# The whole adjacency mask is added on GpSimd, and the results are made on ScalarE

### Which function is being tuned?

```python
def edge_scores(h, a_k):
    e = einsum('bid,bjd->bij', h * a_k[:, 0], h)
    return leaky_relu(e, negative_slope=0.2)

scores = where(adj == 1, edge_scores(x, a_0), -9e15)     # adj == 2, 3, 4: a_1, a_2, a_3
alpha = softmax(scores, axis=-1)
out = layernorm(x + einsum('bij,bjd->bid', alpha, x))     # over the last axis, eps 1e-5
```

### What does the change do?

`PE_MASKED` goes from 512 to 0: from tile 3 on PE adds no mask and POOL adds it in all 1024 columns. POOL makes no results any more; for every four tiles it computes, after the power, the negated mean and the product of that with the inverse deviation (`shift`). ACT makes the results as scale times y plus shift, seven steps behind their tile; the very last one is still DVE's. The power and the shift stand ahead of the mask's add in POOL's step, and the stores are issued one group of four later.

```diff
-PE_MASKED = 512
+PE_MASKED = 0
...
         def make_mask(pool, g):
...
-            if g >= MASK_SLOTS:
+            if g in range(MASK_SLOTS, MASK_SLOTS + PLAIN):
                 pool.wait_ge(edges_ready, g - MASK_SLOTS + 1)
...
+            product(2, 0, True, False)
+            product(2, 1, False, False)
+            if covered == N:
+                product(3, 0, False, False)
+                last = mask_part(True)
+            else:
+                last = product(3, 0, False, True)
             last.then_inc(edges_ready, 1)
...
+        def shifts(pool, n, g, count):
+            rows = slice(g % Y_SLOTS, g % Y_SLOTS + count)
+            pool.tensor_scalar(neg_mean[:, rows], mean_var[:, rows, 0], -1.0, 1.0, ALU.mult, ALU.mult).then_inc(neg_mean_ready, 1)
+            pool.wait_ge(std_ready, n + 1)
+            pool.wait_ge(neg_mean_ready, n + 1)
+            pool.tensor_tensor(shift[:, rows], neg_mean[:, rows], std_inv[:, rows], ALU.mult).then_inc(shift_ready, 1)
+
+        def normalise(act, n, g):
+            k = g // Q % 2
+            act.wait_ge(shift_ready, n + 1)
+            if g >= 2 * Q:
+                act.wait_ge(out_stored[k], 16 * (g // (2 * Q)))
+            r = g % Y_SLOTS
+            return act.activation(y_out[:, k, g % Q, :], y[:, r, 0:D], ACT.Identity, bias=shift[:, r:r + 1],
+                                  scale=std_inv[:, r:r + 1])
...
         def _(pool):
             for g in range(G):
+                if g % Q == 2 and g >= Q:
+                    inverse_std(pool, g // Q - 1, g - Q - 2, Q)
+                if g % Q == 3 and g >= Q:
+                    shifts(pool, g // Q - 1, g - Q - 3, Q)
                 if g + 3 < G:
                     add_mask(pool, g + 3)
                 if g + 5 < G:
                     make_mask(pool, g + 5)
-                if g % Q == 2 and g >= Q:
-                    inverse_std(pool, g // Q - 1, g - Q - 2, Q)
-                if g >= Q + 2:
-                    done = normalise(pool, (g - 2) // Q - 1, g - Q - 2, 1)
...
             inverse_std(pool, QUADS - 1, G - Q, 3)
-            normalise(pool, QUADS - 1, G - Q, 3).then_inc(out_ready, 1)
+            shifts(pool, QUADS - 1, G - Q, 3)
             inverse_std(pool, QUADS, G - 1, 1)
...
         def _(act):
                 if g + 2 < G:
                     exponentials(act, g + 2)
+                if g >= Q + 3:
+                    done = normalise(act, (g - 3) // Q - 1, g - Q - 3)
+                    if g % Q == 2:
+                        done.then_inc(out_ready, 1)
```

More of the change, by code:

```diff
@@ L130, in gnn_layer @@
         std_inv = sb("std_inv", [P, Y_SLOTS])
+        neg_mean = sb("neg_mean", [P, Y_SLOTS])
+        shift = sb("shift", [P, Y_SLOTS])
         variance = sb("variance", [P, G])
@@ L175, in gnn_layer @@
         std_ready = sem("std_ready")
+        neg_mean_ready = sem("neg_mean_ready")
+        shift_ready = sem("shift_ready")
         last_out_ready = sem("last_out_ready")
@@ L424, in edges, with product, mask_part @@
                 pe.wait_ge(scores_ready, g - 1)
[L425 to L434, removed]
+            rows = slice(t * P, (t + 1) * P)
+            covered = masked_on_pe(g)
+            def product(kind, m, start, stop):
+                for c in range(0, N, BANK):
+                    last = pe.matmul(z[:, c:c + BANK], hT[:, b % 2, kind, rows], hT[:, b % 2, m, c:c + BANK],
+                                     start=start, stop=stop)
+                return last
+            def mask_part(stop):
+                pe.wait_ge(mask_ready, g + 1)
+                for c in range(0, covered, BANK):
+                    end = min(c + BANK, covered)
+                    last = pe.matmul(z[:, c:end], ident_bf[:, :], mask[:, g % MASK_SLOTS, c:end], start=False, stop=stop)
+                return last
+            product(2, 0, True, False)
[5 more added lines that the diff above has]
+                last = product(3, 0, False, True)
             last.then_inc(edges_ready, 1)
@@ L551, in inverse_std, with normalise_last @@
             pool.tensor_tensor(std_inv[:, rows], variance[:, g:g + count], power[:, 0:count], ALU.pow).then_inc(std_ready, 1)
-        def normalise(eng, n, g, count):
+        def shifts(pool, n, g, count):
[5 more added lines that the diff above has]
+        def normalise(act, n, g):
             k = g // Q % 2
-            eng.wait_ge(std_ready, n + 1)
+            act.wait_ge(shift_ready, n + 1)
             if g >= 2 * Q:
[L559 to L564, removed]
+                act.wait_ge(out_stored[k], 16 * (g // (2 * Q)))
+            r = g % Y_SLOTS
+            return act.activation(y_out[:, k, g % Q, :], y[:, r, 0:D], ACT.Identity, bias=shift[:, r:r + 1],
+                                  scale=std_inv[:, r:r + 1])
+        def normalise_last(dve, n, g):
+            k = g // Q % 2
+            dve.wait_ge(std_ready, n + 1)
+            dve.wait_ge(out_stored[k], 16 * (g // (2 * Q)))
+            r = g % Y_SLOTS
+            dve.tensor_scalar(y_out[:, k, g % Q, :], y[:, r, 0:D], mean_var[:, r, 0:1], std_inv[:, r:r + 1],
+                              ALU.subtract, ALU.mult).then_inc(last_out_ready, 1)
         def needs_general(eng):
@@ L590, in _ @@
                     load_x(sp, g // T + 1)
-                if g % Q == 3 and g >= 4 * Q:
-                    store_out(sp, g // Q - 4)
+                if g % Q == 3 and g >= 5 * Q:
+                    store_out(sp, g // Q - 5)
             turn_x(sp, B - 1)
-            for i in range(QUADS - 4, QUADS - 1):
+            for i in range(QUADS - 5, QUADS - 1):
                 store_out(sp, i)
@@ L628, in _ @@
             for g in range(G):
-                b, t = g // T, g % T
+                if g % Q == 2 and g >= Q:
+                    inverse_std(pool, g // Q - 1, g - Q - 2, Q)
+                if g % Q == 3 and g >= Q:
+                    shifts(pool, g // Q - 1, g - Q - 3, Q)
                 if g + 3 < G:
@@ L699, in _ @@
                     exponentials(act, g + 2)
+                if g >= Q + 3:
+                    done = normalise(act, (g - 3) // Q - 1, g - Q - 3)
+                    if g % Q == 2:
+                        done.then_inc(out_ready, 1)
+            for s in range(G - Q - 3, G - 1):
+                done = normalise(act, s // Q, s)
+                if s in (G - Q - 1, G - 2):
+                    done.then_inc(out_ready, 1)
             with act.If(needs_general(act)):
@@ L741, in _ @@
             variances(dve, QUADS, G - 1, 1)
-            normalise(dve, QUADS, G - 1, 1).then_inc(last_out_ready, 1)
+            normalise_last(dve, QUADS, G - 1)
             dve.tensor_scalar(faults[:, 2 * G:3 * G], variance[:, :], VAR_LIMIT, -1.0, ALU.is_lt, ALU.mult).then_inc(faults_step, 1)
```

### What does the profiler show before the change?

One profiled execution on the slowest core, in us unless ns is written; L12 is line 12 of the kernel. 1 busy time (PEld: TensorE's weight loads), 2 busy tenths in 40 slices (PEclk: granted clock), 3 DMA queues, 4 the chain that ended last, 5 costly groups with the idle time before them and its releaser, 6 DMA issues.

```text
span 269.2 us, 6857 instructions
## 1 busy us (share of the span) xinstructions
PE 255.5 (95%) x2580; PEld 197.6 (73%) x2580; DVE 214.5 (80%) x460; ACT 210.1 (78%) x226; POOL 205.3 (76%) x220
## 2 busy tenths in 40 slices
PE   6989999999999999999999999999999999999861
PEld 3447877887788777877886887778777877788650
DVE  1458887889779887898779788898878897787863
ACT  3489877978788878878877887889779787887630
POOL 2656457878887887879787787978788788888745
PEclk9999999999999999999999999999999999999997
DMA  4998427638496555939479473957459453501021
GB/s 102 379 355 334 157 99 196 181 116 262 133 203 220 177 186 163 205 144 273 159 178 193 158 259 88 250 173 229 154 171 226 123 182 135 118 2 41 7 74 39
DMA packets 41553, 46.07 MB, mean 171 GB/s; under 512 B 16944, under 2 KB 33328, under 8 KB 41520
## 3 DMA queue, kind: packets, MB, share of 16 engines
q1 hardware_dynamic: 41520, 45.62, 57.9%
HBM read 37.75 MB, written 4.19 MB: 156 GB/s over the span
## 4 chain that ended last, share of the span: by engine, by line
POOL 55%; issue 39%; DMA 3%; POOLq 1%; SPq 0%; DVE 0%; PE 0%
POOL mask L402 24%; POOL y_out L562 17%; POOL sloped L414 7%; POOL std_inv L551 6%; DMA adj_in<-in_adj 3%; POOL x_pair L380 1%; POOLq L401 1%; SPq L576 0%; POOLq L413 0%; POOLq L48 0%; SPq L573 0%; DVE fault_count L745 0%; DVE y_out L562 0%; PE ps_out L675 0%; POOLq L559 0%
## 5 line engine op out<-in xcount | busy, mean ns | idle before, releaser
L489 DVE SCALAR_TENSOR_TENSOR pT_lo<-ps_trans,pT_hi 128x1024 f16<-128x1024 f32 x64 | 78.3, 1223 | 39.6 <-ACT pT_hi L483 39.6
L414 POOL TENSOR_TENSOR sloped<-sloped,mask 128x512 f32<-128x512 f32 x61 | 70.5, 1156 | 48.2 <-ACT sloped L440 47.5
L440 ACT ACTIVATE sloped<-ps_edge 128x1024 f32<-128x1024 f32 x64 | 65.8, 1028 | 42.0 <-PE ps_edge L433 40.2
L428 PE MATMUL ps_edge<-hT 128*128 128x512 f16 x384 | 93.3, 379 | 0.7 <-DVE row_min L452 0.7
L506 PE MATMUL ps_out<-x_pair,pT_hi 128*128 128x129 f16 x512 | 89.9, 220 | 1.9 <-DVE y L520 1.4
L509 PE MATMUL ps_out<-x_pair,pT_lo 128*128 128x129 f16 x512 | 89.9, 220 | 0.0
L508 PE MATMUL ps_out<-x_pair,pT_hi 128*128 128x128 f16 x512 | 89.8, 219 | 0.0
L452 DVE CUSTOM_DVE_ANT_0 neg_scores<-ps_edge,sloped 128x1024 f32<-128x1024 f32 x64 | 77.6, 1212 | 3.7 <-ACT sloped L440 3.7
L462 ACT ACTIVATE probs<-neg_scores,row_min 128x1024 f32<-128x1024 f32 x64 | 73.6, 1150 | 0.0
L474 PEld LDWEIGHTS ps_trans<-ident,probs 128*128 128x128 f32 x512 | 59.2, 141 | 16.1 <-ACT probs L462 4.0
L474 PE MATMUL ps_trans<-ident,probs 128*128 128x128 f32 x512 | 66.5, 273 | 2.8 <-DVE pT_lo L489 2.8
(11 more groups left out here) (47 smaller groups left out, 108.6 us busy)
## 6 DMA issues: line engine op xcount, KB each, us to landing
adj_in<-in_adj SPq DMA_DIRECT2D x64, 512.0 KB, 4.3
out<-y_out SPq DMA_DIRECT2D x15, 256.0 KB, 2.6
x_raw<-in_x SPq DMA_DIRECT2D x7, 512.0 KB, 5.9
x_raw<-in_x SPq DMA_DIRECT2D x2, 256.0 KB, 3.6
x_pair<-hT SPq DMA_TRANSPOSE x14, 4.6
out<-y_out SPq DMA_DIRECT2D x1, 192.0 KB, 2.1
a_cols<-in_a SPq DMA_DIRECT2D x4, 0.5 KB, 5.4
out<-y_out SPq DMA_DIRECT2D x1, 64.0 KB, 1.5
```

Source lines behind the costliest of these rows:

```text
L414: pool.tensor_tensor(sloped[:, g % 2, c:N], sloped[:, g % 2, c:N], mask[:, g % MASK_SLOTS, c:N], ALU.add).then_inc(masked_ready, 1)
L428: pe.matmul(z[:, c:c + BANK], hT[:, b % 2, kind, t * P:(t + 1) * P], hT[:, b % 2, m, c:c + BANK], start=(kind == 2 and m == 0), stop=(kind ...
L440: act.activation(sloped[:, g % 2, :], ps_edge[:, g % 2, :], ACT.Relu, scale=(1.0 - SLOPE) / SLOPE).then_inc(sloped_ready, 1)
L489: dve.scalar_tensor_tensor(pT_lo[:, g % 2, :], ps_trans[:, :, :].rearrange("p t d -> p (t d)"), P_SCALE, pT_hi[:, g % 2, :], op0=ALU.mult, ...
```

### How long did it take before?

| What | Value |
|---|---|
| time, median of 3 (lowest to highest) | 270.35 us (269.83 to 271.52) |
| the profiled execution: time, span in the trace | 271.11 us, 269.2 us |
| busy: PE, DVE, ACT, POOL | 255.5, 214.5, 210.1, 205.3 us |
| granted TensorE clock, mean | 0.993 |
| one plain step, 128.97 to 132.70 us: busy PE, DVE, ACT, POOL | 3.73, 3.02, 2.97, 2.94 us |
| ACT, `sloped` from PSUM, 1024 columns; `hT` from PSUM, 512 columns | 1028 ns; 596 ns |
| POOL, one result `y_out`, 128 columns, x63 | 794 ns |
| POOL waits for ACT's `sloped` (20 to 255 us) | 47.5 us |
| ACT waits for PE's `ps_edge`, DVE for ACT's `pT_hi` (same stretch) | 36.3 us, 35.1 us |
| the end: POOL's power 262.29, three results 263.31 to 265.66, last power 265.65, DVE's last result 266.23 | |

### What did the forecast say?

The prediction took PE, without a gap in the middle of the run, as the bound. From 270.35 us it took 4.5 us for the steps and 1.4 us for the end, giving 264.5 us, range 260.5 to 269.5.

### What happened to the run time?

New time over old: 0.9686, so faster.

The kernel takes 261.5 us (median of 4 runs, 261.39 to 264.53) against 270.4 us before: the ratio is 0.9686, with a 95% interval of 0.9644 to 0.9728, so 8.9 us or 3.1% less. The profiled execution took 261.39 us with a span of 259.6 us, 9.6 us less than the span before.

The account below looks back on a forecast made before the run.

Parts of the forecast that it names:

- POOL can carry the whole add: POOL, without the results: add about 2.25 us for 1024 columns, about 3.65 us a step against PE's mean of about 3.85.
- Its way to no gain: POOL: full add 2.35 us or more, tiny operations 0.4 us each, 3.9 us a step, time about 271 us.
- the plain step: Middle of the run: removing PE's mask matmul offers 0.21 us a step, of which about 0.13 us is gained.
- the ring: Transposes, ACT's high part, DVE's low part, next transposes through one shared PSUM tile: closes in 3.60 us.
- The preparing steps: Steps where ACT was already full: they gain nothing and may lose 0.3 us from ACT's added result.
- The end of the run: POOL's last power waited 2.3 us behind three results; shorter ACT results and an earlier power save about 1.4 us.
- The forecast's own terms: Per eight steps six times 0.13 less about 0.3, put at 0.5 to 0.6 us; times eight, 4 to 5 us.

### Why was the prediction right, and where it missed?

**The main cause.** The kernel is faster because PE, which sets the length of a plain step, lost one matmul of 512 columns in each of 61 tiles. With everything else of the change kept and half of the mask put back on PE, the kernel took 268.69 us instead of 261.5; with the mask left on POOL and a matmul of zeros of the same shape put in its place, 271.9 us. The 3.2 us between the two lie mostly in the pair of steps at a graph's start (8.36 against 7.92 us), where with the matmul of zeros a tiny DVE operation waited beside POOL. Both have plain steps of 3.74 us, and the changed kernel has 3.53 to 3.57 us, with PE busy from end to end.

**What made it possible.** The prediction said that POOL can carry the whole add once the results have left it, and this held. It estimated 2.25 us for the add (measured 2.14 us) and 3.65 us a step in all. POOL was busy for 27.75 of 29.89 us a graph, 3.47 us a step. The room was smaller than the forecast put it: it set 3.65 us against PE's mean of 3.85 us before the change, and the mean step is 3.74 us after it. Its way to no gain, an add of 2.35 us or more and POOL as the bound at 3.9 us, did not come about. With the results left on POOL the kernel took 287.15 us and POOL was busy for 33.20 of 33.42 us. The Trainium skill, GPSIMD Engine Reference, section "3.1 Elementwise — side-by-side cycle accounting", has 4497 ns for such an add of 2048 columns; halved, that is an estimate of 2.25 us, and the trace's 2.14 us is a little below it.

**The step that was mis-sized: the plain step.** The forecast was a gain of 0.13 us, because the ring through the one PSUM tile of the transposes (transposes, high part, low part, transposes) was thought to close in 3.60 us. The measured gain is 0.18 us. The term that was mis-sized is the time from the end of the low part to the next transposes, 0.06 + 0.15 = 0.21 us in the forecast, which no line of the trace before shows as such: PE was not free then, as the mask's matmul held it. In the trace after it is 0.14 to 0.17 us in plain steps, and 0.14 us right behind a preparing step, where the chain of what ended last does run over the low part. With 1.12 us from the transposes to the high part, 1.05 us from there to the low part, its 1.23 us and 0.14 us, the ring closes in about 3.54 us, an estimate from the trace after, and PE's own list takes 3.53 us. In one step the low part ends at 134.23 us, the transposes' matmuls run at 134.39 us, and that is also when the edge products, which take 1.29 us from 133.10 us on, let PE go. So the two limits lie within some 0.02 us of each other. The chain of the plain steps runs over PE, at 3.53 to 3.57 us. Times 6 steps a graph this is 1.1 us instead of 0.8 us.

**The preparing steps: near in size, right in the reason for one of two.** The forecast was that they gain nothing or lose up to 0.3 us, since ACT was full there and a result adds 0.3 us. Each preparing step lost 0.10 us (4.18 to 4.28 us), and a result takes 0.38 us of ACT's time there. But with most of ACT's results left out the time was 261.43 us, the same: the preparing step at a graph's start fell by 0.30 us and the next one rose by 0.31 us. What counts is the pair of steps. At a graph's start DVE's list of eps operation (`eps_part`, 128x4, a part of the normalisation's variance), merge, two splits for the next graph and low part runs without a gap, and the pair takes 7.84 us where PE alone would need 3.54 + 3.54 + 0.44 = 7.52 us; this holds back some 0.3 us a pair. With DVE's eps operation taken out of this pair as well, it fell only by 0.08 us, to 7.76 us; what holds the rest is not shown. The pair in a graph's middle, with no result ahead of it, did fall, from 7.83 to 7.64 us. The same kernel had the eps operation moved too, but in the changed kernel the chain of what ended last runs over ACT in this pair (the exponential, the result, the next graph's preparation) and not over that operation; so there ACT does hold it.

**The end of the run.** The forecast was 1.4 us, the trace has 0.92 us. The last power did start 1.3 us earlier relative to the last variance (0.08 us behind it, before 1.38 us). Then DVE's last result, ready at 256.56 us, waited until 256.77 us for the issue of the store before it, and its store took 1.7 us to land instead of 1.5 us.

**The sum.** Per graph 6 x 0.18 - 2 x 0.10 = 0.9 us, times eight 7.2 us, and 0.9 us at the end: 8.1 us, against 5.9 us forecast and 8.9 us measured. (The forecast's own terms, 6 x 0.13 - 0.3 = 0.48 us a graph, give 3.8 us for eight graphs; it went on with 4.5 us.) The rest, 0.8 us, was not traced to a cause; it is of the size of what the two profiled executions differ in without the change's doing: 0.75 us in when x landed at the start, and 0.68 us in one late transposed x before. 261.5 us lies in the forecast's range, near its lower edge.

### What carries over to other kernels?

Where one engine has no gap, a small instruction moved off it can be worth nearly its whole issue time (0.18 of 0.21 us here), if the engine that takes it still has idle time left after its new duration: make that room first, as here by moving 0.79 us of results a step away. Judge a special step together with the step behind it: relieving one engine in it may only hand the same time to the next engine in the list. When a long instruction goes to POOL, look at which tiny DVE operations with two SBUF inputs now fall beside it.

### What did the runs show of the hardware?

**Tiny DVE operations wait for POOL's instruction to end.** The eps operation and the variance, 128x4 with both inputs in SBUF, take 0.15 us when alone. In the changed kernel 21 of the 30 took 0.27 to 0.75 us, and each of the 21 ended within 0.03 us of the end of a POOL instruction. With half the mask on PE none of the 30 fell beside a POOL instruction, and all took 0.15 us. With three results of four left out and the eps operation one step later, two variances took 2.12 and 2.11 us, from the start of POOL's add to its end; the step of the second, at full clock, was 2.17 us longer than usual. The large DVE operations, with one input in PSUM and one in SBUF, were at 1.21 to 1.23 us in the kernel before and the changed one alike. The Trainium skill, SBUF — State Buffer, section "Who interferes with whom", says that a DVE instruction with two SBUF inputs contends with a GpSimd instruction that reads SBUF, because the second input comes through a read interface that the two share; of DVE's 2-port modes it says that whoever issues first keeps the shared pair for the whole instruction. The traces agree for POOL's making of the mask, to whose end the 21 operations waited, and for its add, which held the two variances for 2.1 us. They do not agree for POOL's results before the change: of the 27 tiny operations that fell beside a result of 0.79 us, the 20 that began 0.44 us or more into it took 0.15 us, and the 7 that began 0.14 us into it took 0.32 us and ended 0.33 us before it did.

**PE's clock fell after one wait of PE and not after another.** In the kernel with three results of four left out and the eps operation one step later, PE stood without work for 2.02 us, as DVE's variance waited for POOL, and took up its matmuls again. Some 1.2 us later the granted clock was 0.50 to 0.52 (1.2 GHz) for about 3.4 us, which cost an estimated 1.7 us beside the wait itself. Eight tiles later in the same run PE stood for 2.01 us in the same way, and the clock stayed at 1.00.

**POOL's add costs by columns beyond a small constant.** 512 columns take 1156 ns, 1024 take 2135 ns: 979 ns for 512 more, 1.91 ns a column, with about 0.18 us constant. A result of 128 columns, with its two factors read from tiles, takes 794 ns on POOL and about 0.4 us of ACT's time.
